# Attention and tree feed-forward: the normalised x transposed by DMA, and x loaded from ScalarE's queue

## The edit

The eight TensorE transposes of a tile and ScalarE's copy out of PSUM are gone. SyncE waits for the low half of the normalised x and issues one transposing DMA of 128 x 1024 float16 (256 KB), SBUF to SBUF. `xnh` and `xT` have two slots each, used in turn. The loads of x from the third quarter on, of Wout and of the leaf values are issued by ScalarE once the scale of W_Q is there, in place of SyncE after the moves of the values; the relay semaphore `x_here` is gone. SyncE's moves of the values come behind the first transposing DMA.

```diff
-        x_here = sem("x_here")
...
# SyncE
-            sp.wait_ge(x_in[0], 16)
-            sp.sem_inc(x_here, 1)
...
-            sp.wait_ge(vd_ones, 1)
-            for b in range(B):
+            def x_T(i, par):
+                wait(sp, xnl_done, i + 1)
+                sp.sem_inc(xT_asked, 1)
+                sp.dma_start_transpose(xT[:, par, :].rearrange("p (c t) -> p c t", t=P),
+                                       xnh[:, par].rearrange("p a d -> p (a d)")).then_inc(xT_ready, 16)
+
+            def body_a(i, par, b, b_before):
+                if has(i, 1):
+                    x_T(i + 1, 1 - par)
+                if isinstance(i, int) and i == -1:
+                    values_to_blocks()
+
+            def values_to_blocks():
+              sp.wait_ge(vd_ones, 1)
+              for b in range(B):
...
-            for q in range(2, NQ):
-                sp.dma_start(xs[:, q * XQ * D:(q + 1) * XQ * D], x_v[q]).then_inc(x_in[q], 16)
-            sp.dma_start(wout_f[:], chunked(WoutT)).then_inc(wout_in, 16)
-            sp.dma_start(lf_f[:], chunked(leafvT)).then_inc(lf_in, 16)
-            for q in range(1, NQ):
-                sp.wait_ge(x_in[q], 16)
-                sp.sem_inc(x_here, 1)
...
-            body(0, 0, 0)
+            iterations_a(sp, body_a, body)
# TensorE
-            def x_T(i, par):
-                wait(pe, xnh_done, i + 1)
-                wait(pe, xnl_done, i + 1)
-                wait(pe, cxT_ready, i - 2)
-                for a in range(2):
-                    for k in range(KC):
-                        at = (a * KC + k) * P
-                        mm = nc.tensor.transpose(tr_bank[:, at:at + P], xnh[:, 0, a, k * P:(k + 1) * P], ident16[:])
-                mm.then_inc(xT_mm, 1)
-
-            def q_chunks(i, ms):
+            def q_chunks(i, par, ms):
                 if ms[0] == 0:
-                    wait(pe, xT_ready, i + 1)
+                    wait(pe, xT_ready, 16 * (i + 1))
                     wait(pe, x2_done, i - 2)
...
-                                                  xT[:, 0, at:at + P], start=(n == k == 0), stop=(n == 2 and k == KC - 1))
+                                                  xT[:, par, at:at + P], start=(n == k == 0), stop=(n == 2 and k == KC - 1))
...
             def ctx_T(i, half):
                 wait(pe, cxl_done, 2 * i + half + 1)
                 if half == 0:
-                    wait(pe, xT_ready, min(i + 3, NT) if isinstance(i, int) else i + 3)
+                    wait(pe, cxT_ready, i)
# VectorE, in stats(i)
-                else:
-                    wait(dve, x_here, x_quarter(i))
+                elif isinstance(i, int) and i == 2:
+                    dve.wait_ge(x_in[0], 16)
+                elif isinstance(i, int) and i == 3:
+                    for q in range(1, NQ):
+                        dve.wait_ge(x_in[q], 16)
# ScalarE
+            act.wait_ge(scale_set[WQ_], 1)
+            for q in range(2, NQ):
+                act.dma_start(xs[:, q * XQ * D:(q + 1) * XQ * D], x_v[q]).then_inc(x_in[q], 16)
+            act.dma_start(wout_f[:], chunked(WoutT)).then_inc(wout_in, 16)
+            act.dma_start(lf_f[:], chunked(leafvT)).then_inc(lf_in, 16)
...
-            def x_high(i):
+            def x_high(i, par):
                 wait(act, xn_done, i + 1)
-                wait(act, xT_mm, i)
-                nc.scalar.activation(xnh[:, 0, 0, :], xn[:, 0, :], ACT.Copy).then_inc(xnh_done, 1)
-
-            def x_T_out(i):
-                wait(act, xT_mm, i + 1)
-                wait(act, q_mm, i)
-                nc.scalar.activation(xT[:, 0, :].bitcast(F32), tr_bank.bitcast(F32), ACT.Copy).then_inc(xT_ready, 1)
+                wait(act, xT_ready, 16 * (i - 1))
+                nc.scalar.activation(xnh[:, par, 0, :], xn[:, 0, :], ACT.Copy).then_inc(xnh_done, 1)
# GpSimd
-            def x_low(i):
+            def x_low(i, par):
                 wait(pool, xnh_done, i + 1)
-                nc.gpsimd.tensor_tensor(xnh[:, 0, 1, :], xn[:, 0, :], xnh[:, 0, 0, :], ALU.subtract).then_inc(xnl_done, 1)
+                nc.gpsimd.tensor_tensor(xnh[:, par, 1, :], xn[:, 0, :], xnh[:, par, 0, :], ALU.subtract).then_inc(xnl_done, 1)
```

More of the change, by code:

```diff
@@ L165, in build @@
             "stats_done", "aggr_done", "veps_done", "rstd_done", "xn_done", "xnh_done", "xnl_done", "xb_done"))
-        xT_mm, xT_ready, q_mm, qf_done, qh_done, ql_done = (sem(n) for n in (
-            "xT_mm", "xT_ready", "q_mm", "qf_done", "qh_done", "ql_done"))
+        xT_asked, xT_ready, q_mm, qf_done, qh_done, ql_done = (sem(n) for n in (
+            "xT_asked", "xT_ready", "q_mm", "qf_done", "qh_done", "ql_done"))
         s_mm, max_done, sub_done, exp_done, pT_mm, pTh_done, pTl_done, pv_mm = (sem(n) for n in (
@@ L483, in body @@
                             project(i - 2, [2, 3])
-                        if has(i, 1):
-                            x_T(i + 1, 1 - par)
                     if g == 1 and has(i, 1):
@@ L488, in body @@
                             pe.wait_ge(lo_set[WQ_], KC)
-                        q_chunks(i + 1, [0, 1])
+                        q_chunks(i + 1, 1 - par, [0, 1])
                     if g == 2:
                         if has(i, 1):
-                            q_chunks(i + 1, [2])
+                            q_chunks(i + 1, 1 - par, [2])
                         if has(i, -1):
@@ L495, in body @@
                         if has(i, 1):
-                            q_chunks(i + 1, [3])
+                            q_chunks(i + 1, 1 - par, [3])
                         if has(i, -1):
@@ L718, in aggregate @@
                 nc.vector.bn_aggr(mv[:, 0, :], st6[:, 0, :]).then_inc(aggr_done, 1)
-            def x_quarter(i):
-                return i // XQ + 1 if isinstance(i, int) else NQ
             def normalise(i):
@@ L1022, in body @@
                         high_half(V_, vh[:, 0, 0, :], vf[:, 0, :], rows=S).then_inc(hi_set[V_], 1)
-                        x_high(i + 2)
+                        x_high(i + 2, par)
                         high_half(V_, vh[:, 1, 0, :], vf[:, 1, :], rows=S).then_inc(hi_set[V_], 1)
@@ L1028, in body @@
                                              ACT.Copy).then_inc(gf_done, 1)
-                    if g == 1 and has(i, 1):
-                        x_T_out(i + 1)
                     if g == 2 and has(i, -1):
@@ L1074, in b_x_high @@
                 wait(act, b_xn, 2 * p + t + 1)
+                if isinstance(p, int) and p == 0:
+                    act.wait_ge(xT_ready, 16 * (NT - 1 + t))
                 wait(act, b_xT_mm, p)
@@ L1212, in body @@
                 if has(i, 2):
-                    x_low(i + 2)
+                    x_low(i + 2, par)
                 if isinstance(i, int) and i == -2:
```

## The program it belongs to

```python
def block_1(x, ctx):                        # cross attention, 16 heads of 32
    xn = layernorm(x)
    Q = heads(xn @ W_Q + b_Q); K = heads(ctx @ W_K + b_K); V = heads(ctx @ W_V + b_V)
    attn = softmax(Q @ K.T / sqrt(32))      # 77 keys
    return x + merge(attn @ V) @ W_O + b_O

def block_2(x):                             # soft decision tree, depth 8
    gate = sigmoid(layernorm(x) @ Wq @ routers.T)        # 255 inner nodes
    leaf = product_of_branches(gate)                     # 256 leaves
    return x + (leaf @ leaf_values) @ Wout_w.T + Wout_b
```

## Baseline

| | |
|---|---|
| Time, median of three runs | 577.27 us (575.13 to 578.05) |
| Profiled execution | 577.78 us, span 576.0 us, mean granted clock 0.94 |
| TensorE matmuls busy | 493.3 us (86%) |
| VectorE busy | 434.5 us (75%) |
| ScalarE busy | 337.9 us (59%) |
| GpSimd busy | 261.7 us (45%) |
| Chain that ended last | TensorE 46%, issue 24%, VectorE 12%, GpSimd 7%, ScalarE 6%, DMA 1% |

### Its profile

How to read it: one execution, slowest core, us unless ns; L and a number is a source line. 1 busy time by engine, 2 the same in 40 slices (tenths; PEclk the granted TensorE clock), 3 DMA queues, 4 the chain that set the end, 5 groups by cost and what they waited for, 6 DMA issues and landing times.

```text
span 576.0 us, 15789 instructions
## 1 busy us (share of the span) xinstructions
PE 493.3 (86%) x5412; PEld 373.3 (65%) x5412; DVE 434.5 (75%) x1032; ACT 337.9 (59%) x610; POOL 261.7 (45%) x382
## 2 busy tenths in 40 slices
PE   4658179999999999955999999999999559999996
PEld 4157158788788688743768878878855446666662
DVE  1445377988988988953998898898975547888874
ACT  1224155666666666632666666666656649888872
POOL 5114165555555555523555455455543244454420
PEclk9777759999999999996999999999999869999999
DMA  9901950000000000000000000000000001111113
GB/s 278 326 1 19 346 206 2 2 0 0 0 0 0 0 0 0 0 1 1 2 2 0 1 0 0 0 0 0 1 2 1 2 1 73 75 74 73 73 76 144
DMA packets 16102, 25.64 MB, mean 45 GB/s; under 512 B 6268, under 2 KB 9980, under 8 KB 15178
## 3 DMA queue, kind: packets, MB, share of 16 engines
q1 hardware_dynamic: 15786, 25.27, 12.3%
q10 hardware_dynamic: 288, 0.00, 0.0%
HBM read 16.57 MB, written 8.39 MB: 43 GB/s over the span
## 4 chain that ended last, share of the span: by engine, by line
PE 46%; issue 24%; DVE 12%; POOL 7%; ACT 6%; DMA 1%; DVEq 1%; SPq 0%; ACTq 0%; POOLq 0%
PE bank L405 14%; PE bank L430 8%; PE bank L369 6%; PE bank L381 5%; PE bank L356 4%; DVE cT L770 3%; ACT pr L993 3%; POOL xnh L1241 3%; DVE df L742 2%; PE bank L394 2%; PE bank L580 1%; DMA wq_f<-in_W_Q 1%; PE bank L552 1%; PE bank L418 1%; POOL rstd L1232 1%
## 5 line engine op out<-in xcount | busy, mean ns | idle before, releaser
L993 ACT ACTIVATE pr<-df,dq 128x308 f32<-128x308 f32 x128 | 70.8, 553 | 73.9 <-DVE df L742 73.9
L405 PE MATMUL bank<-xT,wq_s 128*128 128x128 f16 x1536 | 105.3, 224 | 2.7 <-ACT xT L987 2.6
L356 PE MATMUL bank<-kd,qT 128*128 128x308 f16 x384 | 73.1, 300 | 30.4 <-POOL qT L1170 30.4
L430 PE MATMUL bank<-wo_s,v_room 128*128 128x512 f16 x384 | 93.8, 380 | 0.9 <-ACT v_room L1010 0.7
L405 PEld LDWEIGHTS bank<-xT,wq_s 128*128 128x128 f16 x1536 | 92.2, 100 | 3.5 <-ACT xT L987 2.3
L999 ACT ACTIVATE pT<-bank 103x384 f16<-103x384 f32 x128 | 62.8, 491 | 34.4 <-PE bank L369 28.0
L1183 POOL TENSOR_TENSOR cxh<-cx,cxh 128x256 f16<-128x256 f32 x64 | 43.4, 678 | 74.7 <-ACT cxh L1005 74.6
L369 PE MATMUL bank<-ident,pr 128*103 128x128 f32 x384 | 66.4, 283 | 11.7 <-ACT pr L993 11.7
L734 DVE TENSOR_REDUCE mx<-bank 128x4 f32<-128x308 f32 x128 | 60.1, 469 | 17.8 <-PE bank L356 17.3
L748 DVE TENSOR_TENSOR pT<-bank,pT 103x384 f16<-103x384 f32 x128 | 69.5, 543 | 4.7 <-ACT pT L999 4.6
L369 PEld LDWEIGHTS bank<-ident,pr 128*103 128x103 f32 x384 | 52.4, 172 | 24.9 <-ACT pr L993 13.0
(11 more groups left out here) (103 smaller groups left out, 816.1 us busy)
## 6 DMA issues: line engine op xcount, KB each, us to landing
out_x<-wk_f SPq DMA_DIRECT2D x15, 512.0 KB, 2.6
xs<-in_x SPq DMA_DIRECT2D x7, 1024.0 KB, 12.3
wk_f<-in_W_K SPq DMA_DIRECT2D x4, 256.0 KB, 4.6
wq_f<-in_W_Q SPq DMA_DIRECT2D x1, 1024.0 KB, 8.1
wv_f<-in_W_V SPq DMA_DIRECT2D x1, 1024.0 KB, 9.9
xs<-in_x SPq DMA_DIRECT2D x2, 512.0 KB, 10.6
wo_f<-in_W_O SPq DMA_DIRECT2D x1, 1024.0 KB, 12.2
fq_f<-in_Wq SPq DMA_DIRECT2D x1, 1024.0 KB, 11.9
```

Of the source, the lines that this page charges most:

```text
L356: mm = nc.tensor.matmul(s_bank(n2(g)), qT[:, par, a, g, :], kd[:, b, w, g, :], start=(a == w == 0), stop=(w == 1))
L405: mm = nc.tensor.matmul(qw_bank[:, m * P:(m + 1) * P], wq_s[:, w, k, m * P:(m + 1) * P], xT[:, 0, at:at + P], start=(n == k == 0), stop=(n ...
L430: mm = nc.tensor.matmul(qw_bank, cxT[:, at:at + P], wo_s[:, w, k, :], start=(k == a == w == 0), stop=(k == KC - 1 and w == 1))
L993: nc.scalar.activation(pr[:, g % 2, 0:GS], df[:, g % 2, :], ACT.Exp, scale=dq[:, DQ_EXP:DQ_EXP + 1]).then_inc(exp_done, 1)
```

## On the chip

The edit cost 7.3% of the run time.

The changed kernel takes 618.47 us (median of four runs, 617.22 to 619.53), the kernel before 576.63 us in the four runs taken beside it. The ratio is 1.0725 (95% interval 1.0689 to 1.0761): slower by about 42 us.

The account below looks back on a forecast made before the run. The prediction took one ring of dependences per attention-loop turn as the bound: a turn 2.1 us longer, at 13.1 us, adds 66 us over 31 turns, with the start priced at nothing, giving 643 us, range 605 to 700 us.

Parts of the forecast that it names:

- A ring, not the busy shares, sets the turn.: Attention loop: one ring of dependences through projection, query bias, normalising, split and transpose sets each turn, not engines' busy shares.
- The second slot does not help.: Buffers of split and transposed x: a second slot starts no split earlier, since VectorE gets to it no earlier.
- The DMA needs 4.0 us from the end of the split to the landing.: Transposing DMA in the loop: 4.0 us replaces a 1.88 us slot, making a turn 13.1 us, 2.1 us longer.
- the turn of 10.94 us that was taken for the kernel before: Attention loop before the change: one turn read from the timeline rows as 310.83 - 299.89 = 10.94 us.
- The early x loads are priced at nothing.: Start of the kernel: early loads may delay first transposes or help by a few microseconds; counted as nothing.
- The total.: Whole kernel: 643 us, slower, range 605 to 700 us; chance of slower by over 0.5% 0.95.
- TensorE's clock holds while it waits about 2 us in each turn.: TensorE in the attention loop: idles about 2 us in each turn, yet its clock is expected to hold.
- A fast DMA would give back 0.61 us per turn.: Strongest opposite case: landing within 1.3 us of the split shortens the ring; 31 turns return 19 us: 558 us.

## Afterwards

### Why it came out slower

The main cause of the 42 us is the landing time of the transposing DMA inside a ring of dependences, which the change made the longest path of a turn of the attention loop. Projection of tile i+1, query bias, normalising of tile i+2, its split, its transpose and the next projection follow one another, and each waits for the one before. The work around the ring is 9.15 us. The transposes on TensorE and their copy filled a slot of 1.88 us in it, of which 0.44 us were a wait for TensorE; the DMA, from the end of the split to the projection, fills 2.84 us. The turn is 12.0 us in place of 10.8, which accounts for 29.5 of the 41.0 us between the spans in the last 26 turns and for 2.3 us more in two turns before them. When the projection read the transposed x of the tile before and so did not wait for the landing, with all DMAs in place, the regular turn fell to 10.6 us and the kernel to 576.22 us. When only half the bytes were transposed, the landing and the turn both fell by 0.4 us and the kernel took 605.43 us.

- **A ring, not the busy shares, sets the turn.** Right for the changed kernel, wrong for the one before. Before, TensorE was busy for 123.95 of 127 us of regular turns, and neither the normalising nor the split was in the chain of waits of a turn: TensorE's own work, with the softmax between, set the turn, and the ring had about 0.4 us to spare. In the changed kernel TensorE is busy for 107.77 of 127 us and waits for the transpose in every turn. The part from the projection to the normalising kept its 6.44 us.
- **The second slot does not help.** Not tried with one slot; nothing speaks against it. The transpose is issued as the split ends, and VectorE gets to the normalising no earlier.
- **The DMA needs 4.0 us from the end of the split to the landing.** This term was mis-sized; to the next projection it is 2.84 us. It was set between a store of 512 KB (2.6 us) and loads of 256 KB of W_K (4.6 us), which ran at the start among other loads. In the loop the transposes are nearly all the DMA there is (a DMA share of 0.10), and the landing came out close to the store's. With 2.84 us the sum for the turns would have been 31 x 0.96 = 30 us, and not 66. Measured per turn it is 1.2 us, as the turn of 10.94 us that was taken for the kernel before is one of its longest; the mean of its regular turns is 10.8.
- **The early x loads are priced at nothing.** Missed. 10.2 us of the loss lie ahead of the sixth tile, 7.8 of them ahead of the fourth. With the loads back on SyncE, 7.0 us returned and the kernel took 612.29 us; with the loads moved alone and the transposes on TensorE the kernel took 578.47 us, and nearly nothing was lost by the sixth tile. So neither part costs the start this much alone: the first transpose, issued while the loads fill the DMA engines, lands after 16.9 us, and the second is issued 8.4 us after its split, behind SyncE's moves of the values. With the loads back on SyncE the second transpose is held up just as long, and the fourth tile is only 0.9 us late. How the 7.8 us divide between the two stays open.
- **The total.** The turns were priced at 66 us and measured about 32, the start at nothing and measured about 8. The two errors have opposite signs, so it is partly luck that 643 us came as near to 618 us as it did.
- **TensorE's clock holds while it waits about 2 us in each turn.** Right: the mean granted clock of the execution is 0.936 after and 0.940 before, and 1.00 in a stretch of regular turns in both.
- **A fast DMA would give back 0.61 us per turn.** The case did not arise, but it was overstated. With the landing off the ring the turn gains only 0.2 us over the kernel before. TensorE is then busy for 123.30 of 127 us, so its other work, with the softmax between, sets the turn of 10.6 us.

From 128 to 256 KB the landing grew only from 2.3 to 2.7 us; a straight line through the two leaves 1.9 us at no bytes, an estimate. The Trainium skill, "DMA: Bandwidth & Descriptors", section "Anatomy of one DMA — SWDGE (gpsimd) path", puts a fixed cost of about 2.0 us on a DMA of GpSimd's path, most of it the confirmation of the write. The trace agrees in size, though its DMAs come from SyncE's hardware queue; what the 1.9 us are spent on, no run here shows.

### What to carry to other kernels

Before moving work from an engine to a DMA, find the ring that closes once per turn and compare the DMA's whole time from issue to landing, not the engine's busy time, with the slot that it replaces. Ask also what sets the turn now: a ring that is only just shorter than the work of a busy engine has little room for a longer step. Here a landing of 2.7 us inside the ring cost 1.2 us in every turn, in a queue with nothing else in it. For the landing take a transfer of about the same size in a quiet stretch, and ask separately what else fills the DMA engines, and what its issuing engine has to do first, when the first such DMAs are issued. Where a DMA must stand in a loop, issue it a turn ahead of its use. The Trainium skill, "DMA: Bandwidth & Descriptors", section "Rules for kernel authors", says to issue early and wait late so that the fixed cost overlaps. The run that read the older transpose shows it, with no wait at the projection and 1.4 us less per turn. That run projects the wrong tile, though: a kernel to be kept would have to normalise and split each tile a turn earlier, which was not tried.

### What the runs showed of the hardware

A transposing DMA of 256 KB from SBUF to SBUF landed 2.7 us after its issue in the loop, one of 128 KB 2.3 us; a plain store of 512 KB took 2.6 us. Behind or among the loads it took 12 to 17 us. Issuing loads had a price on the engine that issued them: ScalarE's last of eight issues took 5.55 us, and its first split of W_Q started at 26.65 us in place of 18.54. SyncE's twelve small moves of the values kept it for 10.7 us, and the transpose that was ready behind them was issued 8.4 us late.
